# A post-norm decoder layer on one core: the feed-forward part split into a gate pass, an up pass with the silu in it, and a product that is computed twice

## The chip, the cores and the metric

The kernel runs on one core of one Trainium2 chip. The metric is the time on the device in microseconds (us) for one execution; lower is better. The kernel before was run three times: 4475.21, 4465.03 and 4467.98 us, median 4467.98 us. A core has the engines TensorE (PE; its loads of stationary operands are shown apart as PEld), VectorE (DVE), ScalarE (ACT), GpSimd (POOL) and SyncE (SP), which here issues all data transfers on one queue.

## The reference

A batch of 16 sequences of 512 tokens, width 512, passes through a decoder layer: segment-wise self attention with a memory, cross attention on 77 context tokens, and a feed-forward part, each followed by a residual sum and a layer norm. The change concerns the feed-forward part only. There the weights are quantised in blocks of 32 to 4 bits, and every activation tensor is quantised to 16 bits with one scale for the whole tensor:

```python
def act_qdq(x):
    qmax = 2.0 ** (ACT_BITS - 1) - 1.0
    scale = jnp.maximum(jnp.max(jnp.abs(x)) / qmax, 1e-12)
    return jnp.clip(jnp.round(x / scale), -qmax - 1.0, qmax) * scale
```

In words: x is quantised; gate = x Wg and up = x Wu (512 to 1536) are each quantised; the sigmoid of gate is rounded to 16 bits without sign; silu = gate times sigmoid is quantised; the product silu times up is quantised; down = product Wd (1536 to 512), plus x, layer norm. Since a scale is the maximum of a whole tensor, no element of a tensor can be quantised before all of the tensor exists. This sets the stages: the maximum of gate before the silu, the maximum of silu before its integers, the maxima of silu and up before the product, the maximum of the product before down.

## The kernel before, in words

Each stage of the feed-forward part is a block in which every engine has its own program; engines meet by semaphores, and the stages follow one another with all engines joined between them. There is no scheduler: the order on each engine is the order of the code. NBLK is 16 blocks of 512 tokens; in a block the 1536 hidden rows are J = 12 tiles of 128, in NG = 3 groups of four (a group is 128 x 2048 elements, 1 MB in float32). A matrix product in float32 is made of three passes in a split format (high by high, high by low, low by high).

- `scale_stage` (L1280) reduces an array of per-tile maxima to one value (VectorE L1295, GpSimd L1310 across the partitions, VectorE L1299 to L1303). It runs four times: for x ("xs"), for gate, up and the signed gate maximum ("gus"), for silu ("hs"), for the product ("ps").
- `ffn_weights_stage` quantises the weights and turns them on TensorE (L1268), before gate/up and again ("wd") before down; its transfers are L1201, its first VectorE instruction L1219.
- `gate_up_stage` (L1313): for each block 24 tiles of 12 matmuls (L1392), first gate, then up. ScalarE copies each tile from PSUM to `gu_stage` (L1425), VectorE takes the maxima (L1454, L1455), SP stores groups of four to `gate_up` in memory. Between tiles 12 and 18 TensorE turns the next x (L1377), ScalarE makes its high part (L1410), VectorE its low part (L1441). PSUM has four accumulator banks here.
- `silu_top_stage` works out the silu maximum from the gate maximum alone; its loop over all of gate runs only where that maximum is too small, and has no row in this trace.
- `product_stage` (L1464) loads gate and up again, group by group. GpSimd rounds both to int16 (L1541, L1546), ScalarE makes the sigmoid (L1526), its integer (L1529) and the silu integer (L1532), VectorE multiplies twice (L1556, L1562) and takes the product's maximum (L1564). Products go to memory as `product` (L1496), except for the two first blocks, which stay in SBUF as `ffn_p_in`.
- `down_stage` (L1573) works on 64 tiles of 128 tokens: ScalarE rounds the product (L1634) and makes the high part (L1637), VectorE the low part (L1675), TensorE 36 matmuls (L1650), VectorE adds the residual (L1681) and makes the statistics (L1683 to L1689), GpSimd the power (L1663), VectorE the norm (L1693). SP loads residual tiles (L1604), products of 3 MB for a block (L1600) and stores the result (L1608). PSUM has four banks, everything in SBUF has two buffers.

## Time and profile before

| | |
|---|---|
| median of 3 executions | 4467.98 us (4465.03 to 4475.21) |
| the profiled execution | 4467.81 us, span 4466.0 us |
| TensorE busy | 3765.6 us, 84% |
| VectorE / ScalarE / GpSimd busy | 58% / 34% / 18% |
| memory read / written | 266.88 / 195.04 MB |
| mean granted TensorE clock | 0.923 |

The span is the time from the first instruction to the last; 1.8 us of the execution lie around it. Shares of busy time are means over stages with different limits, so they are read by stage: self and cross attention take the first 2284 us and are not touched; then come the weights, gate/up (2362 to 3444 us), the product (3461 to 3885 us), the down weights and the down stage (3934 to 4459 us). The granted clock is given as a share of 2.4 GHz; 0.5 is 1.2 GHz. The x behind a number in brackets is a count of instructions.

### The profile page before, as it was taken

The page shows a single profiled execution, that of the slowest core. Times are in us where ns is not written, and L with a number is a line of the kernel's source. Part 1 is how long each engine was busy: PE and PEld are TensorE (multiplying, and loading weights), DVE is VectorE, ACT ScalarE, POOL GpSimd, SP SyncE. Part 2 cuts the span into 40 slices and gives each one's busy share as a digit, 9 for nine tenths or more (in the row PEclk, how much of TensorE's full clock was granted, in tenths as well). Part 3 has the DMA queues.
Part 4 walks back from the last instruction along what each step waited for, and adds up shares of the span by engine and source line. Part 5 has one row for each costly group of instructions (what it writes and reads, how often), then busy time and mean ns, then how long its engine had stood idle before and what let it go on. Part 6 is the DMA issues. An engine that isn't in the chain of part 4 may idle for free. (4 is left out here: it accounts for less than half of the span.)

```text
span 4466.0 us, 94015 instructions
## 1 busy us (share of the span) xinstructions
PE 3765.6 (84%) x38672; PEld 3057.8 (68%) x38672; DVE 2575.2 (58%) x4534; ACT 1530.4 (34%) x1970; POOL 811.0 (18%) x519
## 2 busy tenths in 40 slices
PE   7999999999999599999958999999998000089999
PEld 5777777777777477777737888888887000068887
DVE  3555556555566467666674343343343799854544
ACT  3323333322332233333313233223222677433332
POOL 0111111111111011111100000000000799612222
PEclk9999999999999799999968999999999555589999
DMA  2111111111111222222222222222222699734443
GB/s 72 35 36 45 36 35 36 45 35 36 36 35 31 82 66 80 69 78 67 65 78 99 104 113 113 103 113 110 102 115 87 274 390 384 267 113 161 165 148 118
DMA packets 143668, 466.28 MB, mean 104 GB/s; under 512 B 28944, under 2 KB 28944, under 8 KB 111632
## 3 DMA queue, kind: packets, MB, share of 16 engines
q1 hardware_dynamic: 143376, 461.97, 28.6%
q8 instruction: 234, 3.83, 0.4%
q14 instruction: 58, 0.48, 0.0%
HBM read 266.88 MB, written 195.04 MB: 103 GB/s over the span
## 5 line engine op out<-in xcount | busy, mean ns | idle before, releaser
L1425 ACT ACTIVATE gu_stage<-gu_acc,ffn_xs 128x512 f32<-128x512 f32 x384 | 264.6, 689 | 750.4 <-PE gu_acc L1392 750.3
L1455 DVE TENSOR_REDUCE ffn_gu_top<-gu_stage 128x512 f32 (+1 forms) x384 | 261.5, 681 | 374.3 <-ACT gu_stage L1425 374.3
L1268 PE MATMUL wd_w_psum<-ident,wd_w_deq 128*128 128x128 f32 x48 | 13.4, 435 | 468.4 <-DVE wd_w_deq L1241 468.4
L531 POOL TENSOR_TENSOR a_att<-a_att,a_m_out 64x512 f32<-64x512 f32 x128 | 163.8, 1280 | 1225.3 <-DVE a_att L638 1216.4
L1268 PEld LDWEIGHTS wd_w_psum<-ident,wd_w_deq 128*128 128x128 f32 x48 | 8.6, 217 | 473.2 <-DVE wd_w_deq L1241 473.2
L1650 PE MATMUL dn_acc<-ffn_wd_hi,dn_o_hi 128*128 128x512 f32 x768 | 299.9, 391 | 7.9 <-DVE dn_o_lo L1675 7.9
L1392 PE MATMUL gu_acc<-gu_xt_hi,ffn_wu_hi 128*128 128x512 f32 x768 | 304.6, 397 | 0.0
L1392 PE MATMUL gu_acc<-gu_xt_hi,ffn_wg_hi 128*128 128x512 f32 x768 | 299.6, 390 | 1.5 <-DVE gu_xt_lo L1441 1.5
L1392 PE MATMUL gu_acc<-gu_xt_hi,ffn_wu_lo 128*128 128x512 f32 x768 | 300.1, 391 | 0.0
L1650 PE MATMUL dn_acc<-ffn_wd_lo,dn_o_hi 128*128 128x512 f32 x768 | 299.7, 390 | 0.0
L1650 PE MATMUL dn_acc<-ffn_wd_hi,dn_o_lo 128*128 128x512 f32 x768 | 299.7, 390 | 0.0
L1392 PE MATMUL gu_acc<-gu_xt_lo,ffn_wg_hi 128*128 128x512 f32 x768 | 299.5, 390 | 0.0
L1392 PE MATMUL gu_acc<-gu_xt_hi,ffn_wg_lo 128*128 128x512 f32 x768 | 299.4, 390 | 0.0
L1392 PE MATMUL gu_acc<-gu_xt_lo,ffn_wu_hi 128*128 128x512 f32 x768 | 299.3, 390 | 0.0
L1454 DVE TENSOR_REDUCE ffn_gate_max<-gu_stage 128x512 f32 (+1 forms) x192 | 131.7, 686 | 272.9 <-ACT gu_stage L1425 272.7
L1546 POOL TENSOR_SCALAR pr_u_int<-pr_u_in,ffn_ms 128x2048 int16<-128x2048 f32 x48 | 211.9, 4428 | 2.3 <-issue 2.3
L1310 POOL PARTITION_ALL_REDUCE gus_total<-gus_part x1 | 0.4, 374 | 1161.1 <-DVE gus_part L1295 1161.1
L1637 ACT ACTIVATE dn_o_hi<-dn_p_int 128x1536 fp32r<-128x1536 int16 x64 | 95.3, 1490 | 326.1 <-PE dn_acc L1650 326.1
L1663 POOL TENSOR_TENSOR dn_rstd<-dn_var,dn_half 128x1 f32<-128x1 f32 x64 | 118.5, 1852 | 414.0 <-DVE dn_var L1689 414.0
L451 ACT ACTIVATE a_p_t<-a_score 64x1024 f32<-64x1024 f32 x128 | 130.8, 1022 | 160.1 <-PE a_score L327 158.5
L630 DVE TENSOR_TENSOR a_state<-a_mem,a_state 32x132 f32<-32x132 f32 x512 | 148.7, 290 | 54.0 <-PE a_mem L285 48.8
L1681 DVE SCALAR_TENSOR_TENSOR dn_y<-dn_acc,ffn_ms,dn_x_in 128x512 f32<-128x512 f32 x64 | 48.1, 751 | 227.7 <-PE dn_acc L1650 227.7
(282 smaller groups left out, 9709.4 us busy)
## 6 DMA issues: line engine op xcount, KB each, us to landing
gate_up<-gu_stage SPq DMA_DIRECT2D x96, 1024.0 KB, 3.9
pr_g_in<-gate_up SPq DMA_DIRECT2D x48, 1024.0 KB, 7.1
pr_u_in<-gate_up SPq DMA_DIRECT2D x48, 1024.0 KB, 9.7
product<-pr_prd SPq DMA_DIRECT2D x42, 1024.0 KB, 9.2
ffn_p_in<-product SPq DMA_DIRECT2D x14, 3072.0 KB, 10.3
a_x_in<-in_x_t SPq DMA_DIRECT2D x16, 1024.0 KB, 5.2
a_y<-in_x SPq DMA_DIRECT2D x64, 256.0 KB, 2.7
x<-a_y SPq DMA_DIRECT2D x64, 256.0 KB, 2.1
```

What stands on the lines that cost most here:

```text
L451: nc.scalar.activation(p_t[rows, g, :, :], score[rows, :, K * S:2 * K * S], ACT.Exp, scale=SCALE).then_inc(s["exped"], 1)
L531: nc.gpsimd.tensor_tensor(att[rows, r, :], att[rows, r, :], m_out[rows, g, :, :].rearrange("p h w -> p (h w)"), ALU.add).then_inc(s["a_add ...
L630: ins = nc.vector.tensor_tensor(old, mem[rows, 0, 0:K * MW].rearrange("p (f w) -> p f w", f=K), old, ALU.add)
L1392: mm = nc.tensor.matmul(acc[:, j % 4, :], w[:, k, c * P:(c + 1) * P], x[:, k, :], start=(k == 0 and n == 0), stop=(k == K - 1 and n == 2))
L1425: nc.scalar.activation(stage[:, g % 4, j % 4, :], acc[:, j % 4, :], ACT.Copy, scale=xs[:, 1:2]).then_inc(evacuated, 1)
L1454: nc.vector.tensor_reduce(gate_max[:, bass.ds(b * (J // 2) + j, 1)], stage[:, g % 4, j % 4, :], AX, ALU.max)
L1455: nc.vector.tensor_reduce(gu_top[:, j // (J // 2), bass.ds(b * (J // 2) + j % (J // 2), 1)], stage[:, g % 4, j % 4, :], AX, ALU.max, apply ...
L1546: nc.gpsimd.tensor_scalar(u_int[:, s, :], u_in[:, s, :], ms[:, 3:4], 1.0, ALU.mult, ALU.mult).then_inc(u_rounded, 1)
L1637: nc.scalar.activation(o_hi[:, r, :, :], p_int[:, r, :, :], ACT.Copy).then_inc(s["hi_done"], 1)
L1650: mm = nc.tensor.matmul(acc[:, t, :], o[:, r, j, :], w[:, j, :], start=(j == 0 and m == 0), stop=(j == J - 1 and m == 2))
L1663: nc.gpsimd.tensor_tensor(rstd[:, r, :], var[:, r, :], half[:, :], ALU.pow).then_inc(s["powed"], 1)
L1681: nc.vector.scalar_tensor_tensor(y[:, r, :], acc[:, t, :], ms[:, 5:6], x_in[:, r, :], ALU.mult, ALU.add).then_inc(s["added"], 1)
```

## The change

Gate and up become two stages. `gate_stage` makes gate for all blocks and also writes the turned integers of x (int16) to memory, `x2_t`. After it come the gate scale and the silu maximum as before. `up_stage` loads the turned integers, splits them again into high and low, and makes up with eight PSUM banks; between its tiles ScalarE makes the sigmoid and the rounded silu, GpSimd rounds gate, VectorE makes the 16-bit sigmoid and gate times sigmoid. It stores up in float32 and the silu as int16. A new scale stage for up ("us") and a stage that sets two parameters follow. `product_top_stage` loads silu and up and only takes the maximum of the absolute product, by one custom VectorE instruction a group; nothing is stored. `down_stage` loads silu and up instead of the product; ScalarE rounds up a block at a time, VectorE makes the rounded product of each tile anew. The loops of these stages are written out instead of run by registers.

```diff
 gate_stage (per block b; matmuls as before with 12 tiles, acc has 6 banks)
+                sp.wait_ge(moved, b * K + K)
+                sp.dma_start(xt_kept[b], xt_int[:, b % 2, :, :]).then_inc(x_stored[b % 2], 16)
+            def move(b, k):
+                act.wait_ge(turned, b * K + k + 1)
+                nc.scalar.activation(xt_int[:, b % 2, k, :], turn[:, k % 2, :], ACT.Copy).then_inc(moved, 1)
+            def high(b):
+                act.wait_ge(moved, b * K + K)
+                nc.scalar.activation(xt_hi[b % 2][:, :, :], xt_int[:, b % 2, :, :], ACT.Copy).then_inc(hi_done, 1)
+            def low(b):
+                dve.wait_ge(hi_done, b + 1)
+                nc.vector.tensor_tensor(xt_lo[b % 2][:, :, :], xt_int[:, b % 2, :, :], xt_hi[b % 2][:, :, :], ALU.subtract).then_inc(lo_done, 1)
...
 up_stage, ScalarE (i: group, four tiles each)
+            high(0)
+            for i in range(N):
+                b, s = i // NG, i % NG
+                for j in range(4):
+                    n = 4 * i + j
+                    act.wait_ge(products, n + 1)
+                    if j == 0 and i >= 4:
+                        act.wait_ge(u_stored[i % 4], i // 4 * 16)
+                    nc.scalar.activation(stage[:, i % 4, j, :], acc[:, n % 8, :], ACT.Copy, scale=xs[:, 1:2]).then_inc(evacuated, 1)
+                    if j == 0:
+                        sigmoid(i)
+                    if j == 1 and s == 1 and b + 1 < NBLK:
+                        high(b + 1)
+                    if j == 2 and i >= 1:
+                        round_h(i - 1)
+            round_h(N - 1)
 up_stage, GpSimd
+            for i in range(N):
+                pool.wait_ge(g_loaded[i % 2], i // 2 * 16 + 16)
+                if i >= 2:
+                    pool.wait_ge(silu_done, i - 1)
+                nc.gpsimd.tensor_scalar(g_int[:, i % 2, :], g_in[:, i % 2, :], ms[:, 0:1], 1.0, ALU.mult, ALU.mult).then_inc(g_rounded, 1)
 up_stage, VectorE, after the first reduce (L1596) of a group
+                        nc.vector.tensor_scalar(s_int[:, i % 2, :], sig[:, i % 2, :], SIG_ONE, SIG_ONE - 1.0, ALU.mult, ALU.min).then_inc(s_rounded, 1)
+                        nc.vector.tensor_tensor(sig[:, i % 2, :], g_int[:, i % 2, :], s_int[:, i % 2, :], ALU.mult).then_inc(silu_done, 1)
...
 product_top_stage (R = 6 buffers)
+            for i in range(N):
+                if i >= R:
+                    sp.wait_ge(u_ready, i - R + 1)
+                    sp.wait_ge(h_ready, i - R + 1)
+                sp.dma_start(flat(u_in, i % R), group(up, i)).then_inc(u_loaded[i % R], 16)
+                sp.dma_start(flat(h_in, i % R), group(silu, i)).then_inc(h_loaded[i % R], 16)
+            for u in range(2):
+                sp.dma_start(u_kept[u][:, :, :], up[u]).then_inc(kept_loaded[u], 16)
+                sp.dma_start(h_kept[u][:, :, :], silu[u]).then_inc(kept_loaded[u], 16)
...
+                nc.scalar.activation(u_abs[:, i % 2, :], u_in[:, i % R, :], ACT.Abs, scale=ms[:, 3:4]).then_inc(u_ready, 1)
+                nc.scalar.activation(h_abs[:, i % 2, :], h_in[:, i % R, :], ACT.Abs).then_inc(h_ready, 1)
...
+                nc.vector.tensor_tensor_reduce(prod[:, i % 2, :], h_abs[:, i % 2, :], u_abs[:, i % 2, :], 1.0, 0.0, ALU.mult, ALU.max,
+                                               prod_top[:, i:i + 1]).then_inc(topped, 1)
...
 down_stage
+            def load(b):
+                sp.wait_ge(s["u_rounded"], b - 1)
+                sp.dma_start(u_in[b % 2][:, :, :], up[b]).then_inc(loaded[b % 2], 16)
+                sp.wait_ge(s["rounded"], 4 * (b - 1))
+                sp.dma_start(h_in[b % 2][:, :, :], silu[b]).then_inc(loaded[b % 2], 16)
-                    nc.scalar.activation(p_int[:, r, :, :], p_in[u][:, :, t * P:(t + 1) * P], ACT.Copy, scale=ms[:, 4:5]).then_inc(s["rounded"], 1)
+            def round_u(b):
+                act.wait_ge(loaded[b % 2], b // 2 * 32 + 32)
+                nc.scalar.activation(u_int[:, b % 2, :, :], u_in[b % 2][:, :, :], ACT.Copy, scale=ms[:, 3:4]).then_inc(s["u_rounded"], 1)
+            round_u(0)
+            for n in range(N):
+                act.wait_ge(s["rounded"], n + 1)
+                wait(act, s["products"], n - 1)
+                nc.scalar.activation(o_hi[:, n % 2, :, :], p_int[:, n % 2, :, :], ACT.Copy).then_inc(s["hi_done"], 1)
+                if n % 4 == 1 and n // 4 + 1 < NBLK:
+                    round_u(n // 4 + 1)
+            def product(n):
+                nc.vector.scalar_tensor_tensor(p_int[:, n % 2, :, :], h_in[b % 2][:, :, cols], ms[:, 4:5], u_int[:, b % 2, :, cols],
+                                               ALU.mult, ALU.mult).then_inc(s["rounded"], 1)
```

Three places where the order on an engine changes. ScalarE in the up half of a block: `gu_acc` and `up_acc` are the accumulators, `gu_xt_hi` the high part of the next x, `up_sig` the sigmoid, `up_h_int` the silu integer. Before:

```order
L1425 ACTIVATE gu_stage<-gu_acc,ffn_xs 128x512
L1421 REGISTER_ALU
L1425 ACTIVATE gu_stage<-gu_acc,ffn_xs 128x512
L1409 ISA
L1410 ACTIVATE gu_xt_hi<-gu_turn 128x512
L1421 REGISTER_ALU
```

Now, in the middle of the up stage:

```order
L1567 ACTIVATE up_stage<-up_acc,ffn_xs 128x512 x2
L1557 ACTIVATE up_h_int<-up_sig,ffn_ms 128x2048
L1567 ACTIVATE up_stage<-up_acc,ffn_xs 128x512 x2
L1551 ACTIVATE up_sig<-up_g_int,ffn_ms 128x2048
L1567 ACTIVATE up_stage<-up_acc,ffn_xs 128x512 x2
L1557 ACTIVATE up_h_int<-up_sig,ffn_ms 128x2048
```

One sigmoid and one silu rounding stand between the copies of every four tiles; they were in the product stage.

SP from the end of the product stage to the down weights. Before:

```order
L1496 DMA product<-pr_prd 128x2048
L1510 REGISTER_ALU
L1510 COMPARE_AND_BRANCH
L1496 DMA product<-pr_prd 128x2048 x3
L1471 UNCONDITIONAL_BRANCH
L1196 UNCONDITIONAL_BRANCH
L1201 DMA wd_w_in<-in_w_down 128x512 x12
```

Now, from the last loads of the product-maximum stage on:

```order
L1642 DMA pt_u_in<-up 128x2048
L1643 DMA pt_h_in<-silu 128x2048
L1645 DMA ffn_u_in<-up 128x6144
L1646 DMA ffn_h_in<-silu 128x6144
L1645 DMA ffn_u_in<-up 128x6144
L1646 DMA ffn_h_in<-silu 128x6144
L1615 UNCONDITIONAL_BRANCH
L1196 UNCONDITIONAL_BRANCH
L1201 DMA wd_w_in<-in_w_down 128x512 x12
```

Stores of products stood in front of the weight loads; now four loads of two whole blocks for the down stage do.

ScalarE at the start of the down stage (`dn_p_int` the rounded product, `dn_o_hi` its high part, `dn_u_int` the rounded up values of a block). Before:

```order
L1176 UNCONDITIONAL_BRANCH
L1627 UNCONDITIONAL_BRANCH
L1634 ACTIVATE dn_p_int<-ffn_p_in,ffn_ms 128x1536
L1637 ACTIVATE dn_o_hi<-dn_p_int 128x1536
L1634 ACTIVATE dn_p_int<-ffn_p_in,ffn_ms 128x1536
L1637 ACTIVATE dn_o_hi<-dn_p_int 128x1536
```

Now:

```order
L1176 UNCONDITIONAL_BRANCH
L1721 UNCONDITIONAL_BRANCH
L1727 ACTIVATE dn_u_int<-ffn_u_in,ffn_ms 128x6144
L1733 ACTIVATE dn_o_hi<-dn_p_int 128x1536 x2
L1727 ACTIVATE dn_u_int<-ffn_u_in,ffn_ms 128x6144
L1733 ACTIVATE dn_o_hi<-dn_p_int 128x1536 x4
```

Four roundings of a tile became one rounding of a block, ahead of the tile that needs it by two tiles; the products are now VectorE's.

## Rows read from the trace of the kernel before

**Rows 1.** Busy time by stage: stretch, length, busy us, clock, DMA share, GB/s

```profile
2362.00:3444.00 1082.00, 1079.18 (x4863) 892.42 (x4864) 433.01 (x655) 324.03 (x462) 0.00 (x0) 1.00 0.27 107
3461.00:3885.00 424.00, 0.00 (x0) 0.00 (x0) 387.89 (x145) 282.73 (x144) 360.79 (x96) 0.50 0.88 341
3934.00:4459.00 525.00, 524.80 (x2304) 434.27 (x2304) 254.32 (x379) 184.40 (x125) 117.96 (x63) 0.99 0.40 146
```

**Rows 2.** Groups by line and shape: busy us, mean ns, idle before

```profile
L1425 ACT ACTIVATE gu_stage<-gu_acc,ffn_xs 128x512 f32<-128x512 f32 x384 | 264.6, 689 | 750.4 <-PE gu_acc L1392 750.3
L1455 DVE TENSOR_REDUCE ffn_gu_top<-gu_stage 128x512 f32 x336 | 228.9, 681 | 327.1 <-ACT gu_stage L1425 327.1
L1556 DVE SCALAR_TENSOR_TENSOR pr_sig<-pr_s_int,pr_g_int 128x2048 f32<-128x2048 int32 x48 | 149.2, 3158 | 25.2 <-ACT pr_s_int L1529 25.2
L1532 ACT ACTIVATE pr_h_int<-pr_sig,ffn_ms 128x2048 int16<-128x2048 f32 x48 | 95.9, 2001 | 42.2 <-DVE pr_sig L1556 41.2
```

**Rows 3.** Lines one by one: ns min/median/max, first and last start

```profile
L1546 POOL TENSOR_SCALAR pr_u_int<-pr_u_in,ffn_ms x48: 1962/6116/6122, 3484.3 to 3863.4; 128x2048 int16<-128x2048 f32 x48
L1562 DVE TENSOR_TENSOR ffn_p_in<-pr_h_int,pr_u_int x6: 2277/3644/3940, 3494.4 to 3531.1; 128x2048 f32<-128x2048 int16 x6
L1564 DVE TENSOR_REDUCE ffn_prod_top<-pr_prd x42: 2286/2286/2287, 3549.1 to 3877.1; 128x2048 f32 x42
L1634 ACT ACTIVATE dn_p_int<-ffn_p_in,ffn_ms x64: 1554/1558/1574, 3929.3 to 4436.2; 128x1536 int16<-128x1536 f32 x64
L1675 DVE TENSOR_TENSOR dn_o_lo<-dn_p_int,dn_o_hi x64: 1749/1759/1760, 3932.4 to 4444.8; 128x1536 fp32r<-128x1536 int16 x64
```

**Rows 4.** Timeline around the end of gate/up: start us, us, what

```profile
3439.66 0.39 PE L1392 MATMUL gu_acc<-gu_xt_hi,ffn_wu_hi 128*128 128x512 f32 x1
...
3444.19 0.39 PE L1392 MATMUL gu_acc<-gu_xt_hi,ffn_wu_lo 128*128 128x512 f32 x1
...
3450.86 0.61 DVE L1295 TENSOR_REDUCE gus_part<-ffn_gu_top 128x1 f32<-128x192 f32 x2 [4.84 <-PEq L1318]
...
3458.48 0.20 DVE L1295 TENSOR_REDUCE hs_part<-ffn_silu_top 128x1 f32<-128x48 f32 x1 [1.49 <-PEq L1779]
...
3461.26 0.35 SPq L1491 DMA_DIRECT2D pr_g_in<-gate_up  x1
```

**Rows 5.** Two stretches of the product stage, columns as in rows 1

```profile
3464.00:3476.00 12.00, 0.00 (x0) 0.00 (x0) 0.00 (x0) 0.00 (x0) 0.00 (x0) 0.50 1.01 424
3600.00:3700.00 100.00, 0.00 (x0) 0.00 (x0) 98.43 (x37) 72.02 (x37) 95.83 (x25) 0.50 0.99 384
```

**Rows 6.** Timeline of ScalarE in the product stage, three in a row

```profile
3492.01 5.77 ACT L1532 ACTIVATE pr_h_int<-pr_sig,ffn_ms 128x2048 int16<-128x2048 f32 x3
```

**Rows 7.** Timeline from the product's end to the down weights

```profile
3884.71 0.20 DVE L1295 TENSOR_REDUCE ps_part<-ffn_prod_top 128x1 f32<-128x48 f32 x1 [5.31 <-PEq L1471]
3890.35 0.38 POOL L1310 PARTITION_ALL_REDUCE ps_total<-ps_part  x1 [20.85 <-issue]
...
3891.68 23.22 SPq L1201 DMA_DIRECT2D wd_w_in<-in_w_down  x12
3894.47 0.69 DVE L1219 TENSOR_REDUCE wd_w_top<-wd_w_in 128x16 f32<-128x512 f32 x1 [3.29 <-DMA wd_w_in<-in_w_down]
```

**Rows 8.** Timeline at the start of the down stage

```profile
3929.26 1.57 ACT L1634 ACTIVATE dn_p_int<-ffn_p_in,ffn_ms 128x1536 int16<-128x1536 f32 x1 [2.29 <-PEq L1869]
...
3934.20 0.80 PE L1650 MATMUL dn_acc<-ffn_wd_hi,dn_o_hi 128*128 128x512 f32 x1 [7.86 <-DVE dn_o_lo L1675]
...
3939.47 0.40 PE L1650 MATMUL dn_acc<-ffn_wd_hi,dn_o_hi 128*128 128x512 f32 x1
```

**Rows 9.** Timeline at the end of a down tile

```profile
4442.93 0.75 DVE L1681 SCALAR_TENSOR_TENSOR dn_y<-dn_acc,ffn_ms,dn_x_in 128x512 f32<-128x512 f32 x1 [3.51 <-PE dn_acc L1650]
...
4443.71 0.33 SPq L1604 DMA_DIRECT2D dn_x_in<-x  x1
```

**Rows 10.** DMA issues: KB each, median us to landing

```profile
ffn_p_in<-product SPq DMA_DIRECT2D x14, 3072.0 KB, 10.3
```

More of the change, by code:

```diff
@@ L1417, in body @@
-            def body(i, b, u, last):
+                move(0, k)
+            high(0)
+            for b in range(NBLK):
+                more = b + 1 < NBLK
                 for j in range(J):
-                    if j == 3 and not last:
+                    n = b * J + j
+                    if j == 1 and more:
                         round_x(b + 1)
-                    act.wait_ge(products, b * J + j + 1)
-                    g = u * NG + j // 4
-                    if j % 4 == 0:
-                        act.wait_ge(stored[g % 4], (i * (2 * NG // 4) + g // 4) * 16 + 16)
-                    nc.scalar.activation(stage[:, g % 4, j % 4, :], acc[:, j % 4, :], ACT.Copy, scale=xs[:, 1:2]).then_inc(evacuated, 1)
-                    if j in (13, 15, 17, 19) and not last:
-                        high(b + 1, (j - 13) // 2, 1 - u)
@@ L1480, in product_stage @@
[L1480 to L1485 removed]
+            return nc.alloc_semaphore("up_" + name)
@@ new lines, in _ @@
+            store_h(N - 2)
+            store_h(N - 1)
+            store_u(N - 1)
+            for u in range(2):
+                sp.wait_ge(h_stored[u], 16 * N // 2)
+            for s in range(4):
+                sp.wait_ge(u_stored[s], 16 * N // 4)
+        @block.tensor
+        def _(pe):
+            for b in range(NBLK):
+                pe.wait_ge(lo_done, b + 1)
+                for j in range(J):
+                    n = b * J + j
+                    if n >= 8:
+                        pe.wait_ge(evacuated, n - 7)
+                    for k in range(K):
+                        for m, (w, x) in enumerate(((wu_hi, xt_hi[b % 2]), (wu_hi, xt_lo[b % 2]), (wu_lo, xt_hi[b % 2]))):
+                            mm = nc.tensor.matmul(acc[:, n % 8, :], w[:, k, j * P:(j + 1) * P], x[:, k, :],
+                                                  start=(k == 0 and m == 0), stop=(k == K - 1 and m == 2))
+                    mm.then_inc(products, 1)
@@ L1567, in _, with low @@
-            for b, tile in enumerate(kept):
-                block_products(b, tile[:, :, :].rearrange("p (s j) t -> p s (j t)", s=NG))
-            with dve.Fori(len(kept), NBLK) as b:
-                block_products(b, prd)
-def down_stage(nc, p_in, loaded, prod, x2, out, wd_hi, wd_lo, ms, NBLK):
+            def low(b):
+                dve.wait_ge(hi_done, b + 1)
+                nc.vector.tensor_tensor(xt_lo[b % 2][:, :, :], xt_int[:, b % 2, :, :], xt_hi[b % 2][:, :, :], ALU.subtract).then_inc(lo_done, 1)
@@ L1576, in down_stage @@
+def down_stage(nc, h_in, u_in, loaded, up, silu, x2, out, wd_hi, wd_lo, ms, NBLK):
     J = HID // P
@@ L1610, in emit @@
-            def emit(b, u, first, last):
-                for t in range(4):
-                    load_x(b * 4 + t, b, t)
-                    if t == 0 and not first and not last:
-                        sp.wait_ge(s["rounded"], b * 4)
-                        load(b + 1, 1 - u)
-                    if t >= 2:
-                        store(b * 4 + t - 2, b, t - 2)
-                    elif not first:
-                        store(b * 4 + t - 2, b - 1, t + 2)
-            batches(sp, NBLK, emit)
@@ L1641, in _ @@
         @block.tensor
         def _(pe):
-            def emit(b, u, first, last):
-                for t in range(4):
-                    n, r = b * 4 + t, t % 2
-                    pe.wait_ge(s["lo_done"], n + 1)
-                    wait(pe, s["added"], n - 3)
-                    for j in range(J):
-                        for m, (o, w) in enumerate(((o_hi, wd_hi), (o_hi, wd_lo), (o_lo, wd_hi))):
-                            mm = nc.tensor.matmul(acc[:, t, :], o[:, r, j, :], w[:, j, :],
-                                                  start=(j == 0 and m == 0), stop=(j == J - 1 and m == 2))
-                    mm.then_inc(s["products"], 1)
@@ L1654, in _ @@
-            batches(pe, NBLK, emit)
+            for n in range(N):
+                pe.wait_ge(s["lo_done"], n + 1)
+                wait(pe, s["added"], n - 3)
+                for j in range(J):
+                    for m, (o, w) in enumerate(((o_hi, wd_hi), (o_hi, wd_lo), (o_lo, wd_hi))):
+                        mm = nc.tensor.matmul(acc[:, n % 4, :], o[:, n % 2, j, :], w[:, j, :],
+                                              start=(j == 0 and m == 0), stop=(j == J - 1 and m == 2))
+                mm.then_inc(s["products"], 1)
@@ L1744, in ffn_phase @@
+        u_in = [sb(f"u_in{u}", [P, J, TB]) for u in range(2)]
+        loaded = [nc.alloc_semaphore(f"dn_loaded{u}") for u in range(2)]
+        product_top_stage(nc, up, silu, ms, prod_top, h_in, u_in, loaded, NBLK)
         scale_stage(nc, [(prod_top[:, :], ps)], "ps")
```

477 lines of the change are left out of this document (256 added, 221 removed).

## The prediction

> **What bounds the kernel now.** I read the busy time by stage first, then the groups by line, then the timeline at the seams between stages, last the transfers. The stages stand behind one another, so each is judged by its own limit. In gate/up TensorE is busy 1079 of 1082 us at full clock (1.00); ScalarE has 324 us, VectorE 433, GpSimd nothing [rows 1]. The matmul pace is (3444.19 - 3439.66) / 20 = 0.2265 us [rows 4], so the 4608 matmuls take 1044 us; the rest is the turning of x. Down is the same: 2304 x 0.2265 = 522 of 525 us. Between them lies the product stage: 424 us without one matmul, VectorE 388 us and GpSimd 361 us busy, DMA share 0.88 [rows 1], 0.99 at 384 GB/s in its middle [rows 5]. So 0.42 ms in 4.47 is work that TensorE waits for, while the engines that do it are half idle under the matmuls. The reader is to see in [rows 2] that ScalarE sat 750 us waiting for TensorE in gate/up.
>
> **What the change does to the sum.** I follow one chain from the first gate matmul to the end, against the profiled execution (4467.8 us; it stands at the median, 4467.98).
>
> 1. *Gate start.* The high and low parts of x are now made of a block at once (128 x 2048), not by quarters. Before the first matmul there is one high of 2.0 us (L1532, same size [rows 2]) and one low of 2.3 us (1759 ns for 1536 columns [rows 3], times 4/3) where the last quarter stood: **+3 us**. Later blocks are made under matmuls.
>
> 2. *TensorE work.* Gate and up have the same 4608 matmuls and the same turning of x (up takes its x from memory). But the engine starts twice. After the idle stretch ahead of down, its first 12 matmuls took 3939.47 - 3934.20 = 5.3 us instead of 2.7 [rows 8]. The second start pays this again: **+2.5 us**.
>
> 3. *The silu work under up.* A group of four up tiles lasts 48 x 0.2265 = 10.87 us. In it ScalarE has four copies (4 x 0.69), a sigmoid and a silu rounding (2.0 each) and a third of a high part: 7.4 us. VectorE has four maxima (4 x 0.68), the 16-bit sigmoid (at most 2.3, as L1564), gate times sigmoid (2.3 to 3.2, L1562's minimum and L1556's mean), a third of a low part (0.8), and waits up to 1.3 us for the sigmoid: 9.4 to 10.3 us. GpSimd has one rounding, 2.0 to 6.1 us [rows 2, 3]. All stay under 10.87, and TensorE can run eight tiles ahead (21.7 us). I cost it at **0**; the cover is thinnest on VectorE (rival C).
>
> 4. *The seams.* Before, 16.7 us lay between the last up matmul (3444.6, its end) and the first load of the product stage (3461.3) [rows 4]. Now they lie between gate and up, 0.3 us less as one of three scales is gone, and then the first 0.52 MB of x must land (10.3 us for 3.15 MB [rows 10], less 2.62 / 0.424: 4.1 us), and be made high (2.0) and low (2.3): 16.4 + 8.4 = 24.8 us in all. Behind up comes a new seam: 6.3 us to the first reduce (3444.6 to 3450.9 [rows 4]), then the scale: GpSimd has run another kind of instruction before, as ahead of "ps", where 5.6 us passed between reduce and all-reduce; 3884.7 to 3891.7 is 7.0 us [rows 7], and 0.8 for the parameters: **14.1 us**.
>
> 5. *The product maximum*, from its first load to the landing of the first down weights. ScalarE: 96 passes over 128 x 2048; three in a row took 5.77 us, so (5.77 - 2.0) / 2 = 1.885 us each [rows 6] when nothing is between; I take 1.95: 187 us. VectorE: 48 custom multiply-and-maximum instructions, which the trace does not show. Below, a single pass like L1564, 2.29 us: 110 us; above, a multiply and a maximum apart, 2.28 + 2.29 = 4.57 us: 219 us [rows 3]. I take the single pass, since one instruction reads each operand once. DMA: 48 x (1.049 + 0.524) MB = 75.5 MB, and 2 x (3.146 + 1.573) = 9.4 MB kept for down, 84.9 MB in front of the first weight load on the same queue. Loads alone ran at 424 GB/s [rows 5], loads mixed with stores at 384. Here are only loads: 84.9 / 0.424 = 200.2 us, plus 2.9 to start and land (10.3 - 3.146 / 0.424 [rows 10]) and 0.6 for the weight load itself: **203.7 us**. The compute side comes out beside it: 6.4 to the first pair, 187, a last VectorE pass 2.3, scales 4.5 (hs_part 3458.5 to 3461.3 [rows 4], and the branch), landing 2.8 (3891.7 to 3894.5 [rows 7]): 203 us. What bounded the stage before, VectorE and GpSimd in turn, is gone; transfers and ScalarE are late next, together. Before, the same stretch took 3894.5 - 3461.3 = 433.2 us [rows 4, 7].
>
> 6. *Down start.* Before: rounding, high, low, 4.9 us from 3929.26 to 3934.20 [rows 8]. Now ScalarE first rounds a block of 6144 columns: 2.0 us at 2048 and 1.56 at 1536 columns make 0.86 ns a column, so 5.5 us; then product 1.8 (as L1675), high 1.5, low 1.8: 10.8 us. **+5.9 us**.
>
> 7. *Down, each block.* A tile lasts 36 x 0.2265 = 8.15 us. VectorE gains the product (1.8) on 4.0 us a tile (254/64 [rows 1]); ScalarE loses 1.56 and gains 5.5/4. Both fit. The wait: ScalarE's in-order queue holds the block rounding between two high parts. Its load is issued behind the residual load of tile 4b, 1.3 us after tile 4b - 2 ends (0.78 to that load [rows 9], then its own issue). It carries 4.72 MB instead of 3.15: 10.3 us [rows 10] + 1.57 / 0.424 = 14.0 us. So it lands at 15.3, is rounded by 20.9, the next high part ends at 22.4, the low at 24.2; TensorE wants it at 3 x 8.15 = 24.45. Slack 0.3 us: at 384 GB/s it is short by 0.9, 14 blocks, 13 us. Range 0 to 13; I take **+4 us**.
>
> Sum over what changes, end of up to landing of down weights: before 16.7 + 433.2 = 449.9; now 24.8 + 14.1 + 203.7 = 242.6; difference -207.3. With +3, +2.5, +5.9 and +4: -191.9. 4467.8 - 191.9 = **4276 us**, 4.3% less.
>
> **The rivals.**
>
> *A. The loads do not reach the burst rate.* The burst of [rows 5] is 12 us long and has ScalarE idle; in the long run 384 was reached. Then step 5 is 84.9 / 0.384 + 3.5 = 225 us, +21, and down loses the 13 of step 7 instead of 4: 4306 us. For it: the only long row. Against it: that row has 44 MB of stores among it and buffers that wait for VectorE. Chance 20%, 2 of them for a rate still below 384 (at 350 GB/s, 246 us and 4319). The burst of 424 GB/s was measured here [rows 5]. The Trainium skill, "DMA: Bandwidth & Descriptors", section Specifications, gives a limit of about 358 GB/s of HBM for a core. By that rule the stage would be 84.9 / 0.358 + 3.5 = 241 us and the kernel near 4313. The trace disagrees, in both rows.
>
> *B. The custom instruction costs two passes.* 4.57 x 48 = 219 us, VectorE is the bound of step 5: 6.4 + 2 + 219 + 4.5 + 2.8 = 235 us, +30: 4306 us. For: no row shows it. Chance 7%.
>
> *C. Slower than before: VectorE and GpSimd shut each other out under up.* In the product stage GpSimd's rounding, 1.96 us alone, had a median of 6.12, and L1562 had 3.64 against 2.28 [rows 3]: the two slow each other. If VectorE stood through a whole 6.1 us each group, the group would be 10.3 + 6.1 = 16.4 us; buffers of four groups fill, and TensorE goes at this pace: +5.5 us x 48 = +265: 4541 us. It decides from a VectorE time of 10.87 us a group on, and is slower than before from 14.9 (192 us / 48 = 4.0 more). Against: VectorE's reduces were 2286 ns, minimum and maximum alike [rows 3], so it is GpSimd that waits, and L1562 lost 1.4 us, not 6. Chance 3%.
>
> *D. The down stage is starved.* If the block load takes 13 us for 3 MB and not 10, as some may, each of 14 blocks stalls 3 us: +42, less the 4 taken: 4314. Chance 7%.
>
> *E. The same lockout at GpSimd's own length.* If VectorE loses only the 1.96 us that the rounding takes alone [rows 3], a group is 12.3 us, +1.4 x 48 = +67: 4343 us. For: L1562 lost 1.4 us when it met GpSimd. Against: most of VectorE's time under up is reduces, which lost nothing. Chance 3%. The Trainium skill, "SBUF — State Buffer", section "SBUF: two separate sides", tells of a port pair that VectorE and GpSimd hold for a whole instruction while the other fully blocks; by that rule, with every group met, the time is this one. The trace agrees for two-operand instructions and not for reduces.
>
> **How the numbers follow.** The forecast has 60%, with its own range of 4264 (no stall in down, and 8 us off the seams) to 4290. A 20, B 7, C 3, D 7, E 3. The range for 8 in 10 takes in A and B: 4262 to 4312. A change below 0.2% (9 us) could not be told from none. Only C ends above that, and only if its price passes 192 us: faster 0.96, within 0.2% 0.01, slower 0.03.
>
> **What would show it.** In the changed profile: two stretches of full TensorE, about 554 and 522 us, 24 us between them; a matmul pace of 0.2265 us in up (a slower one: C or E); a gap from the last up matmul to the first down weight of some 219 us, with the DMA share at 1.0 and 420 GB/s (step 5) or 384 (A); the custom instruction at 2.3 us (4.5: B); ScalarE passes at 1.9; in down a TensorE wait of under 1 us once in four tiles (3 us: D), and 525 to 530 us in all. The forecast is wrong if the up stage lasts over 540 us or the gap over 230.

## The result, and the profile after

The changed kernel took 4326.73 us (median of 4: 4314.66, 4333.0, 4332.31, 4321.14), the kernel before beside it 4466.5 us; ratio 0.9686, 95% interval 0.9662 to 0.9711. So it is 3.1% faster; 4276 us and 4.3% were forecast, and 4326.7 lies above the range of 4262 to 4312. The direction was right, over a fourth of the expected gain is missing. The profiled execution is the fastest of the four (4314.66 us, span 4312.9).

The busy time by stage, in the columns of [rows 1] (stretch, length, then busy us of TensorE, its weight loads, VectorE, ScalarE and GpSimd, granted clock, DMA share, GB/s): gate, up, the product maximum, down.

```profile
2360.00:2956.00 596.00, 564.84 (x2544) 462.22 (x2544) 289.41 (x414) 213.80 (x282) 0.00 (x0) 0.98 0.33 121
2979.00:3504.00 525.00, 524.10 (x2304) 433.52 (x2304) 337.89 (x303) 338.81 (x302) 94.62 (x48) 1.00 0.67 248
3520.00:3727.00 207.00, 0.00 (x0) 0.00 (x0) 111.46 (x101) 181.09 (x96) 0.35 (x1) 0.50 1.01 415
3772.00:4306.00 534.00, 528.50 (x2304) 435.12 (x2304) 355.33 (x441) 173.51 (x78) 102.37 (x63) 0.99 0.49 186
```

The reader is to see two things. The up pass is what the change promised: 524.10 us of matmuls in 525, with 338 us of ScalarE and 338 us of VectorE under them. The gate pass is not: TensorE is busy 564.84 of 596 us, at 0.98 of the clock, where gate/up before had 1079 of 1082 at 1.00. From the first to the last matmul of each stage (starts and ends), against the forecast's steps (its gate pass is 1075.8 + 2.5 - 524.4 us):

| stretch | before | forecast | measured |
|---|---|---|---|
| first scale to first gate matmul | 84.1 | 87.1 | 86.4 |
| gate pass | (half of 1075.8) | 553.9 | 594.8 |
| gate to up | | 24.8 | 24.5 |
| up pass | (half of 1075.8) | 524.4 | 524.1 |
| up to first product load | 16.7 | 14.1 | 16.3 |
| to landing of down weights | 433.2 | 203.7 | 206.6 |
| to first down matmul | 39.7 | 45.6 | 45.5 |
| down | 525.1 | 529 | 534.0 |

One row carries the miss: gate, 40.9 us. The others add up to +8.7 us. The attention stages ahead, which the change does not touch, ended 10.9 us earlier in this execution than in the profiled one of before (first scale at 2273.8 and 2284.7), and over the twelve profiles of this study it lay between 2271.7 and 2290.0, so a single execution can differ by as much without a cause in the feed-forward part. Stages are steadier, but not exact: in the eight profiles whose gate pass is as in the changed kernel it took 594.8 to 599.5 us, and down took 531.1 to 537.8 us in the nine whose down stage is.

The waits of the gate pass (who waited for whom, us in total, times, longest):

```profile
ACT ga_x_int L1389 <- DMA ffn_x_in<-x: 100.9, 14, 8.8
PE ga_turn L1365 <- DVE ga_x_q L1425: 29.9, 14, 3.7
ACT ga_xt_int L1395 <- PE ga_turn L1365: 20.9, 14, 1.9
```

And one of the 14, on SP, ScalarE, VectorE and TensorE (start us, us, what):

```profile
2576.47 11.70 SPq L1350 DMA_DIRECT2D gate<-ga_stage  x2
2588.21 0.43 SPq L1345 DMA_DIRECT2D ffn_x_in<-x  x1
```

```profile
2588.53 0.69 ACT L1414 ACTIVATE ga_stage<-ga_acc,ffn_xs 128x512 f32<-128x512 f32 x1 [2.03 <-PE ga_acc L1378]
2596.30 2.00 ACT L1389 ACTIVATE ga_x_int<-ffn_x_in,ffn_xs 128x2048 int16<-128x2048 f32 x1 [7.08 <-DMA ffn_x_in<-x]
2598.21 2.40 ACT L1414 ACTIVATE ga_stage<-ga_acc,ffn_xs 128x512 f32<-128x512 f32 x4
```

```profile
2600.11 1.22 DVE L1425 CAST ga_x_q<-ga_x_int 128x2048 f32<-128x2048 int16 x1
```

```profile
2598.98 0.39 PE L1378 MATMUL ga_acc<-ga_xt_hi,ffn_wg_lo 128*128 128x512 f32 x1
2601.39 0.66 PE L1365 MATMUL ga_turn<-ident,ga_x_q 128*128 128x128 f32 x4 [2.01 <-DVE ga_x_q L1425]
```

SP issues the load of the next x only behind the last gate store of the block before, 2588.2; x lands 8 us later; ScalarE, which has come to its rounding behind the copy of the first tile, stands 7.1 us; the rounded x waits for VectorE's place in its own order; TensorE comes to the turns after its fifth tile and stands 2 us. Before, SP had the same order, but a block was 24 tiles long, ScalarE asked behind the third copy and TensorE after the thirteenth tile.

The trace of the kernel before had this in it. ScalarE already waited for x there, a little in each block. And in one block (the others are like it) VectorE had the rounded x ready, by its cast, at 2452.6, and TensorE turned it at 2473.3:

```profile
ACT gu_x_int L1406 <- DMA ffn_x_in<-x: 4.7, 14, 0.5
```

```profile
2451.36 1.22 DVE L1437 CAST gu_x_q<-gu_x_int 128x2048 f32<-128x2048 int16 x1
```

```profile
2473.33 0.60 PE L1377 MATMUL gu_turn<-ident,gu_x_q 128*128 128x128 f32 x4
```

That is a slack of 20.8 us (20.7 to 21.0 in the other blocks). The turns now come eight tiles earlier in a block, 8 x 2.72 = 21.7 us, so TensorE is there 0.9 us too soon; and the load took 8.0 us in the median instead of 6.8. Together that is the stand of 2 us.

Where TensorE has stood, the granted clock falls to 0.5 of 2.4 GHz in some cases: in the block before this one six matmuls behind the turns, after a stand of 1.96 us, start 0.43 us apart, not 0.2265. There were five such stretches in the pass, besides the one at its start.

The other rows that answer to those of before. Rounding, sigmoid integer and silu under up, answering [rows 2, 3], and the custom instruction and ScalarE's two passes:

```profile
L1582 POOL TENSOR_SCALAR up_g_int<-up_g_in,ffn_ms x48: 1961/1972/1976, 2982.7 to 3480.7; 128x2048 int16<-128x2048 f32 x48
L1600 DVE TENSOR_SCALAR up_s_int<-up_sig x48: 1226/1227/1228, 2986.8 to 3498.1; 128x2048 uint16<-128x2048 f32 x48
L1602 DVE TENSOR_TENSOR up_sig<-up_g_int,up_s_int x48: 2291/2293/2293, 2988.0 to 3499.4; 128x2048 f32<-128x2048 int16 x48
L1665 DVE CUSTOM_DVE_ANT_0 pt_prod<-pt_h_abs,pt_u_abs x48: 2291/2293/2294, 3528.8 to 3706.5; 128x2048 f32<-128x2048 int16 x48
L1654 ACT ACTIVATE pt_u_abs<-pt_u_in,ffn_ms x48: 2001/2002/2003, 3524.9 to 3702.5; 128x2048 int16<-128x2048 f32 x48
L1656 ACT ACTIVATE pt_h_abs<-pt_h_in x48: 1892/1893/1896, 3526.8 to 3704.4; 128x2048 int16<-128x2048 int16 x48
```

The custom instruction is one pass, 2.29 us (B falls). GpSimd's rounding took 1.96 to 1.98 us in all 48 groups, so VectorE never held it up. The other way round the two engines did meet, once for every block but the first. VectorE's two-operand subtract that makes the low part of the next x took 2.29 us for the first block, with no rounding beside it, and 3.17 to 3.82 us in the 15 others, each with a rounding still running when it started:

```profile
L1588 DVE TENSOR_TENSOR up_xt_lo<-up_xt_int,up_xt_hi x16: 2293/3171/3817, 2977.2 to 3459.3; 128x2048 fp32r<-128x2048 int16 x16
```

```profile
3001.36 1.97 POOL L1582 TENSOR_SCALAR up_g_int<-up_g_in,ffn_ms 128x2048 int16<-128x2048 f32 x1 [8.89 <-DVE up_sig L1602]
```

```profile
3001.11 1.27 DVE L1596 TENSOR_REDUCE ffn_up_top<-up_stage 128x1 f32<-128x512 f32 x2
3002.30 3.17 DVE L1588 TENSOR_TENSOR up_xt_lo<-up_xt_int,up_xt_hi 128x2048 fp32r<-128x2048 int16 x1
```

The rounding ends at 3003.3 and the subtract 2.1 us later, its own length alone; the reduce beside the same rounding is as long as ever. That cost VectorE 0.9 to 1.5 us a block, 15 us in the pass, and the pass nothing, as VectorE had slack. Gate times sigmoid, two-operand work too and three times as frequent, met a rounding in none of the 48 groups: a rounding began at the earliest 0.2 us behind the end of such a multiply. So C and E fall as prices of the pass (524.1 us), not as a behaviour of the engines. And the end of the product maximum, answering [rows 7]:

```profile
3709.08 0.20 DVE L1295 TENSOR_REDUCE ps_part<-ffn_prod_top 128x1 f32<-128x48 f32 x1 [0.33 <-PEq L1615]
3709.38 0.35 POOL L1310 PARTITION_ALL_REDUCE ps_total<-ps_part  x1 [191.31 <-DVE ps_part L1295]
...
3710.68 18.52 SPq L1201 DMA_DIRECT2D wd_w_in<-in_w_down  x5
3726.53 0.69 DVE L1219 TENSOR_REDUCE wd_w_top<-wd_w_in 128x16 f32<-128x512 f32 x1 [16.35 <-DMA wd_w_in<-in_w_down]
```

The scale is ready at 3710.7, but the first weights land 16 us later: the 9.4 MB kept for down stand in front of them.

### The profile page after: what moved, and what is told of

It is laid out like the page before. It is cut to its first block and busy times, and to the rows that moved or that the text cites. A ratio compares the mean times of both kernels' runs of the same rounds, so it can differ in the third digit from the quotient of the medians.

```text
span 4312.9 us, 90868 instructions
## 1 busy us (share of the span) xinstructions
PE 3772.2 (87%) x38672; PEld 3056.5 (71%) x38672; DVE 2602.3 (60%) x4614; ACT 1655.8 (38%) x2002; POOL 529.2 (12%) x472
## 5 line engine op out<-in xcount | busy, mean ns | idle before, releaser
L1535 PE MATMUL up_acc<-up_xt_hi,ffn_wu_hi 128*128 128x512 f32 x768 | 299.7, 390 | 24.5 <-DVE up_xt_lo L1588 24.5
L1378 PE MATMUL ga_acc<-ga_xt_hi,ffn_wg_hi 128*128 128x512 f32 x768 | 308.8, 402 | 5.0 <-DVE ga_xt_lo L1429 5.0
L1378 PE MATMUL ga_acc<-ga_xt_hi,ffn_wg_lo 128*128 128x512 f32 x768 | 303.5, 395 | 0.0
L1378 PE MATMUL ga_acc<-ga_xt_lo,ffn_wg_hi 128*128 128x512 f32 x768 | 303.3, 395 | 0.0
L1535 PE MATMUL up_acc<-up_xt_lo,ffn_wu_hi 128*128 128x512 f32 x768 | 299.3, 390 | 0.0
L1535 PE MATMUL up_acc<-up_xt_hi,ffn_wu_lo 128*128 128x512 f32 x768 | 299.2, 390 | 0.0
L1567 ACT ACTIVATE up_stage<-up_acc,ffn_xs 128x512 f32<-128x512 f32 x192 | 132.6, 690 | 188.0 <-PE up_acc L1535 174.7
L1535 PEld LDWEIGHTS up_acc<-up_xt_hi,ffn_wu_hi 128*128 128x128 f32 x768 | 144.5, 188 | 54.9 <-DVE up_xt_lo L1588 25.0
L1744 PEld LDWEIGHTS dn_acc<-ffn_wd_hi,dn_o_hi 128*128 128x128 f32 x768 | 145.2, 189 | 51.9 <-DVE dn_o_lo L1769 21.6
L1378 PEld LDWEIGHTS ga_acc<-ga_xt_hi,ffn_wg_hi 128*128 128x128 f32 x768 | 146.8, 191 | 34.2 <-DVE ga_xt_lo L1429 5.2
## 6 DMA issues: line engine op xcount, KB each, us to landing
ffn_u_in<-up SPq DMA_DIRECT2D x16, 3072.0 KB, 10.1
```

Source lines behind the costliest of these rows:

```text
L1378: mm = nc.tensor.matmul(acc[:, n % 6, :], w[:, k, j * P:(j + 1) * P], x[:, k, :], start=(k == 0 and m == 0), stop=(k == K - 1 and m == 2))
L1535: mm = nc.tensor.matmul(acc[:, n % 8, :], w[:, k, j * P:(j + 1) * P], x[:, k, :], start=(k == 0 and m == 0), stop=(k == K - 1 and m == 2))
L1567: nc.scalar.activation(stage[:, i % 4, j, :], acc[:, n % 8, :], ACT.Copy, scale=xs[:, 1:2]).then_inc(evacuated, 1)
L1744: mm = nc.tensor.matmul(acc[:, n % 4, :], o[:, n % 2, j, :], w[:, j, :], start=(j == 0 and m == 0), stop=(j == J - 1 and m == 2))
```

## The experiments

Theory: the gate pass is long because the load of the next x has its place in SP's order behind a store that comes too late for a block of 12 tiles. Rivals: the turns, now in four tiles in a row, are too close together; or the clock falls for another reason. Ten runs were made, of nine further kernels and of the changed one again. Three were timed against the kernel before with an interval; the other seven are one run each, and are read by the lengths of their stages.

**The load of x one block earlier.**

```diff
+            def load(b):
+                sp.wait_ge(x_rounded, b)
+                sp.dma_start(x_in[:, :, :], x2[b]).then_inc(x_loaded, 16)
+
+            load(1)
             for b in range(NBLK):
-                if b + 1 < NBLK:
-                    sp.wait_ge(x_rounded, b + 1)
-                    sp.dma_start(x_in[:, :, :], x2[b + 1]).then_inc(x_loaded, 16)
...
                     sp.dma_start(gate[b, :, 4 * g:4 * g + 4, :], stage[:, g, :, :]).then_inc(stored[g], 16)
+                    if g == 0 and b + 2 < NBLK:
+                        load(b + 2)
```

> In the changed kernel SP issues the load of the next x behind the last gate store of the block before, so x lands some 10 us into the block, while ScalarE asks for it after the second tile; TensorE then stood 29.9 us in all before the turns and its clock fell five times; the gate pass took 595 us instead of 554. Here SP issues the same load one block earlier, behind the first gate store. Theory 1 (place in SP's order): ScalarE's wait for x (100.9 us in 14) goes, TensorE's wait for the turned x goes under 3 us, the clock stays at 1.0, the gate pass takes 553 to 558 us and the kernel loses about 40 us: some 4285 us against 4327 (ratio to the kernel before about 0.959). Rival 2 (the turns stand in four tiles in a row and TensorE waits for ScalarE to empty the two turn buffers): the gate pass stays at 590 to 595. Rival 3 (the half-clock windows have another cause): the 30 us of waits go, the windows stay, about 563 us.

Measured: 4275.77 us, ratio 0.959 (0.9574 to 0.9606). The gate pass took 554.2 us, at a clock of 1.00; past the first block neither ScalarE nor TensorE has a wait for x in its rows. (ScalarE asks for x behind the first tile, not the second, as I had written.) In this profile:

```profile
2579.72 0.69 ACT L1418 ACTIVATE ga_stage<-ga_acc,ffn_xs 128x512 f32<-128x512 f32 x1 [2.03 <-PE ga_acc L1382]
2580.31 1.99 ACT L1393 ACTIVATE ga_x_int<-ffn_x_in,ffn_xs 128x2048 int16<-128x2048 f32 x1
2582.44 0.69 ACT L1418 ACTIVATE ga_stage<-ga_acc,ffn_xs 128x512 f32<-128x512 f32 x1
```

```profile
2367.00:2921.00 554.00, 553.88 (x2544) 457.40 (x2544) 292.90 (x412) 216.34 (x282) 0.00 (x0) 1.00 0.35 130
```

The rounding follows its copy at once. The turns stand in the same four tiles as in the changed kernel, so the second theory falls; the half-clock stretches went with the waits, so the third does too. Of the 40.6 us, 29.9 were TensorE's waits; how the other 10.7 divide, the next kernel shows.

**The same by the other end: x is asked for later.**

```diff
-                    if j in (4, 5, 6, 7) and b + 1 < NBLK:
-                        transposes(b + 1, j - 4)
+                    if j in (5, 6, 7, 8) and b + 1 < NBLK:
+                        transposes(b + 1, j - 5)
...
-                    if j == 1 and more:
+                    if j == 3 and more:
                         round_x(b + 1)
```

(two of six places; the cast comes two tiles later as well, the copies of the turned x, its high and its low part one tile)

> SP's order stays as it is; in the gate pass the rounding of x comes after tile 3 instead of 1, the cast after 4 instead of 2, the turns in tiles 5 to 8, high and low parts one tile later. Theory 1 (x lands late): x lands 9.6 us into the block and is now asked for at about 8 to 11 us and needed by TensorE at 16.3 us instead of 13.6: the TensorE wait goes here too, gate pass 554 to 560 us. Rival 2 (turns too close together): still 590 to 595.

Measured: 4305.68 us, one run; gate pass 582.9 us, which is neither my 554 to 560 nor the rival's 590 to 595. The wait for the turned x is gone as expected, but the gain was under a third of what I expected, since I had not followed the chain to its end:

```profile
PE ga_acc L1378 <- DVE ga_xt_lo L1429: 28.6, 16, 5.0
ACT ga_x_int L1389 <- DMA ffn_x_in<-x: 9.3, 14, 2.9
PE ga_turn L1365 <- DVE ga_x_q L1425: 0.5, 1, 0.5
```

The low part now comes a tile later and is late for the next block: TensorE stands 1.57 us at each of the 15 block starts, 24.1 us with the 0.5 (the row's 28.6 has 5.0 from before the first block in it). Yet past the start of the pass the granted clock stayed at 1.00. So stands of 1.57 us brought no stretch at half clock, and a pass with them is 28.7 us longer than the one of 554.2: each costs 0.3 us more than its row says. By that, as an estimate, some 4 of the 10.7 us above went with the 14 stands themselves, and some 7 at half clock (36 more starts 0.43 us apart than in the first kernel, 0.2 us each). Both kernels agree with the theory and only the first removes the cause.

**The kept blocks behind the down weights.**

```diff
-            for u in range(2):
-                sp.dma_start(u_kept[u][:, :, :], up[u]).then_inc(kept_loaded[u], 16)
-                sp.dma_start(h_kept[u][:, :, :], silu[u]).then_inc(kept_loaded[u], 16)
...
-            ffn_weights_stage(nc, ident, [(w_down, wd_hi, wd_lo)], "wd", lambda sp: None)
+            def keep(sp):
+                for u in range(2):
+                    sp.dma_start(u_in[u][:, :, :], up[u]).then_inc(loaded[u], 16)
+                    sp.dma_start(h_in[u][:, :, :], silu[u]).then_inc(loaded[u], 16)
+
+            ffn_weights_stage(nc, ident, [(w_down, wd_hi, wd_lo)], "wd", keep)
```

> The four loads of the two first blocks for down (9.4 MB) go behind the twelve loads of the down weights instead of in front of them. In the changed kernel the first weight load waited 16.3 us instead of 3. Theory: it lands 3 us after its issue, the weights stage of 34 us hides the 9.4 MB (22 us), and the stretch from the first product-maximum load to the down start shrinks by 13 us, from 252 to 239 us. Rival: the loads only move the wait: the down stage's first rounding of up waits for them, or weight loads 5 to 12 mix with them, and less than 5 us is won.

Measured: 4318.47 us, one run (its attention part was 16 us longer than in the profile above); the stretch to the landing of the weights fell from 206.6 to 193.6 us, the weights stage stayed (45.5 and 45.9), down too (534.0 and 533.4). From the first load of the product maximum to the first down matmul that is 239.5 us, as expected.

**Up's load two tiles earlier in down.**

(`load` is split into `load_u` and `load_h`)

```diff
+                if n % 4 == 2 and n < N - 8:
+                    load_u(n // 4 + 2)
                 if n % 4 == 0 and 4 <= n < N - 4:
-                    load(n // 4 + 1)
+                    load_h(n // 4 + 1)
```

> In down the 3 MB load of up for a block is issued two tiles earlier than the silu load, as its buffer is free by then. In the changed kernel ScalarE waited 85.7 us in 14 for the silu load behind it, VectorE 18.9 us for stores of results behind both, TensorE 5.5 us, and down took 534 us against 525. Theory: the ScalarE wait falls under 30 us, TensorE's wait under 1 us, down takes 525 to 528. Rival (VectorE's added product, not the load, delays the low parts): down stays at 532 to 535 us.

Measured: 4307.38 us, one run; down took 525.4 us instead of 534.0, against 525.1 us in the kernel before, where VectorE made no products in it. So the products cost nothing there. ScalarE's wait for the load fell from 85.7 us to 1.0:

```profile
ACT dn_u_int L1731 <- DMA ffn_h_in<-silu: 1.0, 1, 1.0
```

In the changed kernel it was

```profile
ACT dn_u_int L1727 <- DMA ffn_h_in<-silu: 85.7, 14, 8.6
DVE dn_y L1776 <- DMA out_x<-dn_y: 18.9, 5, 5.1
```

The second row of these is one that I had not foreseen: result stores stood behind 4.7 MB on the same queue, and VectorE waited for their buffers. It lies nearer to the loss than the first. ScalarE was late in all 14 blocks, but TensorE stood in only five, 5.5 us in all, and each of the five stands ended some 8 us behind the end of one of VectorE's five waits; in the nine other blocks ScalarE waited 5.3 to 5.8 us and TensorE not at all. In the five the block loads were slower too (ScalarE waited 6.2 to 8.6 us), and the edit removes both waits, so the two are not told apart.

**What bounds the product maximum.** Three kernels that leave work out, so that they take another maximum: the first leaves out ScalarE's passes over silu, the second most loads of silu, the third both. The waits that go with the edits are left out here.

```diff
-                nc.scalar.activation(h_abs[:, i % 2, :], h_in[:, i % R, :], ACT.Abs).then_inc(h_ready, 1)
...
-                nc.vector.tensor_tensor_reduce(prod[:, i % 2, :], h_abs[:, i % 2, :], u_abs[:, i % 2, :], ...
+                nc.vector.tensor_tensor_reduce(prod[:, i % 2, :], h_in[:, i % R, :], u_abs[:, i % 2, :], ...
```

> In the product-maximum stage ScalarE's pass over the silu is left out (VectorE takes the signed silu integers, so the maximum is of another quantity); all loads stay. The stage took 206.6 us from its first load to the landing of the first down weight; ScalarE ran 96 passes in 181.4 us without a gap, the DMA share was 1.01 at 415 GB/s. Theory (both limits lie together): with 48 passes fewer the loads are the limit, 84.9 MB at 424 GB/s and 3.5 us: 203 to 205 us. Rival (ScalarE alone is the limit, loads have room): under 180 us.

```diff
-                sp.dma_start(flat(h_in, i % R), group(silu, i)).then_inc(h_loaded[i % R], 16)
+                if i < R:
+                    sp.dma_start(flat(h_in, i % R), group(silu, i)).then_inc(h_loaded[i % R], 16)
```

> In the product-maximum stage only the first six silu groups are loaded, the others are read stale from the buffers (so the maximum is of other data); ScalarE and VectorE work as before. 22 MB fewer. Theory (both limits together): ScalarE still needs 181 us, the last loads and the kept blocks now fit under it, the first down weight lands 3 us after its issue: 193 to 196 us, no less. Rival (only the transfers are the limit): 62.9 MB, about 152 us.

> Both omissions together: half of ScalarE's passes and 22 MB of loads left out of the product-maximum stage. Theory (two limits together): only now does the stage shrink much, to the 62.9 MB, 148 + 3.5 = 152 us (VectorE has 48 x 2.4 = 115 us, ScalarE 96). Rival (a third limit, the custom VectorE instruction or the six buffers): stays over 180 us.

Measured, for the stretch of 206.6 us: 206.5, 189.9 and 152.9 us (4333.52, 4315.6 and 4265.84 us, one run each). With half of ScalarE's passes gone the loads go at the same rate, and ScalarE waits for them in all 48 groups; with fewer loads the stage is ScalarE's 181 us and its ends, 3 us less than the least that I had expected (193). Both left out give the 152 us of the theory. Rows of the first and the third, and of the changed kernel for comparison:

```profile
3550.00:3700.00 150.00, 0.00 (x0) 0.00 (x0) 91.69 (x80) 79.27 (x40) 0.00 (x0) 0.50 1.02 417
```

```profile
3540.00:3640.00 100.00, 0.00 (x0) 0.00 (x0) 87.25 (x77) 76.14 (x39) 0.00 (x0) 0.50 1.01 420
```

```profile
3530.00:3700.00 170.00, 0.00 (x0) 0.00 (x0) 103.43 (x91) 169.65 (x91) 0.00 (x0) 0.50 1.02 417
```

ScalarE (169.65 of 170) and the transfers (share 1.02) are both full in the last; neither alone is worth more than 17 us.

**Where the cover under up ends.**

```diff
+                        for k in range(2):
+                            nc.vector.tensor_tensor(spare[:, :], g_int[:, i % 2, :], s_int[:, i % 2, :], ALU.mult).then_inc(spared, 1)
+                            dve.wait_ge(spared, 2 * i + k + 1)
                         nc.vector.tensor_tensor(sig[:, i % 2, :], g_int[:, i % 2, :], s_int[:, i % 2, :], ALU.mult).then_inc(silu_done, 1)
```

> In the up pass VectorE does two more multiplies of 128 x 2048 a group (2.29 us each), into a spare buffer. VectorE had 7.0 us a group and waited 1.2 us for the sigmoid, against 10.87 us of matmuls. Theory (the cover ends where VectorE's chain passes TensorE's time of a group): 7.0 + 1.2 + 4.6 = 12.8 us a group, the up pass takes some 48 x 12.8 = 615 us instead of 524. Rival (the wait for the sigmoid is slack that vanishes when VectorE is late): 11.6 x 48 = 558 us. If the two engines shut each other out, GpSimd's rounding of gate comes late too, over 640 us.

Measured: 4363.2 us, one run; the up pass 555.2 us. That is the rival's number within 3 us, 11.6 x 48 = 558, and not my 615: once VectorE is late its wait for the sigmoid falls from 57.9 us to

```profile
DVE up_s_int L1601 <- ACT up_sig L1552: 1.5, 2, 1.2
```

so waits of an engine that has slack, and work added to it, don't simply add up. VectorE was busy 7.0 of the 10.87 us of a group in the changed kernel, so it had 3.8 us in hand, not the 0.6 to 1.5 of the forecast, which had taken 2.3 us for the 16-bit sigmoid (it took 1.23) and had added the wait for ScalarE.

**The three edits together, and the changed kernel beside it.**

> The changed kernel with three of its orders on SP changed together: the next x of the gate pass loaded a block earlier, the kept blocks behind the down weights, up's 3 MB loads in down two tiles earlier. Alone they took 40.6 us off the gate pass (594.8 to 554.2), 13.0 off the product-maximum stretch (206.6 to 193.6) and 8.6 off down (534.0 to 525.4). Theory: three waits in three stages add up, -62 us against the changed kernel; ratio to the kernel before 0.954 (0.959 of the first alone, less 22 of 4460). Rival: the kept blocks, now behind the weights, and up's earlier loads meet at the start of down, and the second and third give under 10 us together: 0.957.

> The changed kernel as it is, on the same chip beside the version above: 0.966 to 0.971 of the kernel before; gate 595 to 599 us, up 524, product maximum 206.6, down 533 to 538. What differs from run to run should lie in the attention stages ahead, which no edit touches.

Measured: 4261.89 us (4250.22 to 4265.81), ratio 0.9546 (0.9526 to 0.9567), against 4330.61 us and 0.9702 (0.9684 to 0.972) of the changed kernel on the same chip. The stages of all of them:

| | gate | up | to down weights | down |
|---|---|---|---|---|
| changed kernel | 594.8 | 524.1 | 206.6 | 534.0 |
| again | 599.5 | 523.9 | 206.7 | 535.0 |
| x earlier | 554.2 | 524.2 | 206.6 | 536.5 |
| x asked later | 582.9 | 525.1 | 206.6 | 531.1 |
| kept blocks late | 595.2 | 524.3 | 193.6 | 533.4 |
| up's load earlier | 598.3 | 524.2 | 206.6 | 525.4 |
| all three | 554.1 | 524.2 | 193.2 | 525.3 |

The three add up: against the row "again" 45.4 + 13.5 + 9.7 = 68.6 us by stages, and 4330.61 - 4261.89 = 68.7 by medians. The ratio is the theory's 0.954; the rival's 0.957 lies just outside the interval. This version beats both kernels: 1.6% under the changed one, 4.5% under the one before.

## Why the prediction was wrong

The main mechanism (silu work hidden under up, a product stage bound by transfers and ScalarE) and most prices were right; one wait was not seen. By its steps:

1. *Gate start*, +3: 2.3. But its last sentence, "Later blocks are made under matmuls", is **the step that failed**, together with step 2's "the same turning of x". I counted each instruction of the turning and found it equal, and did not ask where in SP's order its load stands once a block has half as many tiles; the 20.8 us of slack and the 21.7 us taken from it, above, were both to be had from the trace of before. Shown by the first experiment: with this load moved and nothing else, the pass takes 554.2 us; the forecast had 553.9. Price 40.9 us, of which 29.9 are waits of TensorE, and of the other 11 some 7 matmuls at 1.2 GHz after them (an estimate, above). I had placed all rivals in the up pass, the product maximum and down; none covered gate, and the range was too narrow for that reason.
2. *Second start of TensorE*, +2.5: up took 524.1 against 524.4.
3. *Silu under up*, 0: right, and not thinly covered: 3.8 us a group of VectorE were left. The prices of rival C and of the lockout E are not there, since the pass took 524.1 us, but the behaviour is. The Trainium skill, "SBUF — State Buffer", section "SBUF: two separate sides", says that the one of the two that starts first has the shared port pair for its whole instruction while the other is fully blocked, if VectorE reads two operands in SBUF. The trace agrees: with a rounding running, the two-operand subtract ended 2.1 us after it, in 3.17 us instead of 2.29. The rule asks for that second operand, so the reduces, which lost nothing, agree with it too; the prediction took it too widely when it set the reduces against it. In the kernel with two more multiplies on VectorE the reverse is seen once: a rounding that started 0.3 us into a subtract took 3.86 us. The pass lost nothing because the multiply met no rounding and because VectorE had slack.
4. *Seams*: 24.5 for 24.8; 16.3 for 14.1. The second was a term mis-sized by 2 us: from the last up matmul to the first reduce 8.3 us passed, not the 6.3 taken from [rows 4], where no silu was still to be rounded and stored (here the last rounding ends at 3506.2, 2.6 us after the last matmul).
5. *Product maximum*, 203.7: 206.6. That transfers and ScalarE would bound it together was right and is shown by the three omissions. The term mis-sized is the rate: 84.9 / 0.417 is 203.6 and not 200.2 us; ScalarE needed 181 us, not 187. Rival A falls: 417 GB/s over 170 us of loads alone. The limit of about 358 GB/s of a core in the Trainium skill, "DMA: Bandwidth & Descriptors", Specifications, is a stack's 716 GB/s divided by two cores. Here one core runs, and the trace shows 417 to 424; no run here has both cores at work.
6. *Down start*, +5.9: 45.5 us against 39.7 before, +5.8. (The four terms of that step add up to 10.6 us and not to 10.8, which makes +5.7.)
7. *Down, each block*, +4 (0 to 13): 534.0 against 525.1, +8.9. The load is late in ScalarE's order as told, but in nine of 14 blocks that cost TensorE nothing; the stores behind it on the queue, and VectorE's waits for them, were missing. Rival D has nothing for it: up's 3 MB landed in 10.1 us in the median.

Sum of the misses: -0.7 + 40.9 - 0.3 - 0.3 + 2.2 + 2.9 - 0.1 + 5 = +49.6; less 10.9 of the attention stages it gives 4276 + 38.7 = 4314.7, the profiled execution. That rival D (4314) and the estimate by 358 GB/s (4313) stand close to this number is chance; neither cause is in the trace.

## What to carry to other kernels

When a pass is split or a block made shorter, recompute every deadline that was given in blocks or tiles: a prefetch that stands behind the last store of a block in an in-order queue keeps its lateness in us while the slack shrinks with the block. Read three times for each load: when it is issued, when it lands, when the first engine asks. Where several transfers share one queue, put what is needed first in front of what is large: here 13 us and 9 us lay in that alone. And when two limits lie within a few per cent, as ScalarE and the transfers in the product maximum, cutting one gives little.
